# Similarity numbers as extra columns of the message products, and one block-diagonal distance product for four graphs

### What does this kernel compute?

```python
def _L1_gnn_ref(x, mask, w_se, b_se, ..., w_msg, b_msg, w_ih, b_ih, w_hh, b_hh):
    ...
    s = x @ w_se.T + b_se                       # w_se is (3, 256)
    sq = jnp.sum(s * s, axis=-1)
    dist = sq[:, :, None] + sq[:, None, :] - 2.0 * jnp.einsum('bnd,bmd->bnm', s, s)
    A = jnp.exp(-dist) * mask                   # mask is the adjacency
    msg = jax.nn.relu(x @ w_msg.T + b_msg)      # w_msg is (256, 256)
    x_nmp = jnp.einsum('bnm,bmd->bnd', A, msg)
    x_in = jnp.concatenate([x_conv, x_nmp], axis=-1)
    gi = x_in @ w_ih.T + b_ih
    gh = x @ w_hh.T + b_hh
    gi_r, gi_z, gi_n = (gi[..., :d], gi[..., d:2 * d], gi[..., 2 * d:])
    gh_r, gh_z, gh_n = (gh[..., :d], gh[..., d:2 * d], gh[..., 2 * d:])
    r = jax.nn.sigmoid(gi_r + gh_r)
    z = jax.nn.sigmoid(gi_z + gh_z)
    nn_ = jnp.tanh(gi_n + r * gh_n)
    return (1.0 - z) * nn_ + z * x

x = _layernorm(x + _L1_gnn_ref(x, adj, ...), axis=-1)
```

### What does the change do?

The three weights of the similarity numbers, with a zero column, become columns 256 to 259 of the message weights, so the message products, in two halves of two graphs, give them with nodes on partitions. VectorE adds the bias, squares, and makes for each graph a 27-number left and right side of the distance (high parts, low parts, ones). TensorE transposes both sides of all four graphs at once, ahead of the last third of a gate product. ScalarE copies the left one; VectorE spreads the right one into a block-diagonal operand, and one product of 108 rows by 512 columns gives the distances of the four graphs. The similarity products, the ScalarE and VectorE operations on 27 partitions, and the four distance products are gone.

```diff
--- before.py
+++ after.py
...
-    NS = w_se.shape[-1]
+    MW = w_ms.shape[-1]
+    NS = 3
+    NR = B * 3 * 3 * NS
...
-        sq = sb("sq", [NS, T])
-        left = sb("left", [NS, T])
-        right = sb("right", [NS, T])
-        left_h = sb("left_h", [NS, T], F32R)
-        right_h = sb("right_h", [NS, T], F32R)
-        left_s = sb("left_s", [NS, T], F32R)
-        right_s = sb("right_s", [NS, T], F32R)
+        sv = sb("sv", [P, B, 2, NS])
+        left = sb("left", [P, B, 3, 3 * NS], F32R)
+        right = sb("right", [P, B, 3, 3 * NS], F32R)
+        left_t = sb("left_t", [NR, P], F32R)
+        right_t = sb("right_t", [NR, B, P], F32R)
...
                 if live(3):
                     r_tanh(gg, 0)
-                if live(2):
-                    reached(act, s_s, ga + 1)
-                    reached(act, s_d, ga)
-                    nc.scalar.activation(sq[:, :], ps_s[0:NS, :], ACT.Square, bias=bs[:, 0:1]).then_inc(s_sact, 1)
-                    for side, part in ((0, left), (1, right)):
-                        nc.scalar.activation(part[:, :], ps_s[0:NS, :], ACT.Identity, bias=con[:, side:side + 1],
-                                             scale=fm[:, 3 * side + 1:3 * side + 2]).then_inc(s_sact, 1)
                 if live(4):
                     go = i - 4
                     reached(act, s_sh, go + 1)
                     for b in range(B):
                         nc.scalar.activation(yo[:, b], ps_y[:, b], ACT.Identity, bias=shift[:, b:b + 1],
                                              scale=rstd[:, b:b + 1]).then_inc(s_yo, 1)
-                if live(2):
-                    reached(act, s_mpre, 2 * ga + 2)
-                    reached(act, s_nm, KD * ga)
-                    nc.scalar.activation(mh[:, :, :], mpre[:, :, :], ACT.Relu).then_inc(s_mh, 1)
-                    for side, (row, high) in enumerate(((left, left_h), (right, right_h))):
-                        reached(act, s_lr, 2 * ga + side + 1)
-                        nc.scalar.activation(high[:, :], row[:, :], ACT.Copy).then_inc(s_lrh, 1)
                 if live(3):
                     n_tanh(gg, 0)
                 if live(2):
                     reached(act, s_t2, 2 * KD * ga)
                     for j in range(KD):
                         nc.scalar.activation(xs[:, j], xg[:, v, j], ACT.Identity, bias=shift2[:, j:j + 1]).then_inc(s_xs, 1)
+                if live(2):
+                    reached(act, s_lt, ga + 1)
+                    reached(act, s_d, ga)
+                    nc.scalar.activation(left_t[:, :], ps_s[0:NR, 0:P], ACT.Copy).then_inc(s_lrs, 1)
+                    reached(act, s_mpre, 2 * ga + 2)
+                    reached(act, s_nm, KD * ga)
+                    nc.scalar.activation(mh[:, :, :], mpre[:, :, :], ACT.Relu).then_inc(s_mh, 1)
                 if live(3):
                     z_tanh(gg, 0)
...
+            nc.gpsimd.memset(left[:, :, 1:3, 0:NS].bitcast(F32), 1.0).then_inc(s_k, 1)
+            nc.gpsimd.memset(left[:, :, 0, 0:NS].bitcast(F32), 0.0).then_inc(s_k, 1)
+            nc.gpsimd.memset(right[:, :, 0:3:2, NS:2 * NS].bitcast(F32), 1.0).then_inc(s_k, 1)
+            nc.gpsimd.memset(right[:, :, 1, NS:2 * NS].bitcast(F32), 0.0).then_inc(s_k, 1)
+            pool.wait_ge(s_k, 6)
...
+            def numbers(g, h):
+                reached(dve, s_m, 2 * g + h + 1)
+                nc.vector.tensor_tensor(sv[:, 2 * h:2 * h + 2, 1], ps_m[:, :, D:D + NS], bs_row[:, :, :], ALU.add).then_inc(s_sv, 1)
+            def messages(g, h):
+                if h == 0:
+                    reached(dve, s_ml, g)
+                nc.vector.tensor_tensor(mpre[:, 2 * h:2 * h + 2], ps_m[:, :, 0:D], bm_row[:, :, :], ALU.add).then_inc(s_mpre, 1)
+            def sides(g):
+                both = sv.rearrange("p b k n -> p b (k n)")
+                apart = right.rearrange("p b c (x n) -> p b c x n", n=NS)
+                reached(dve, s_sv, 8 * g + 2)
+                nc.vector.scalar_tensor_tensor(sv[:, :, 0], sv[:, :, 1], -1.0, sv[:, :, 1], ALU.mult, ALU.mult).then_inc(s_sv, 1)
+                reached(dve, s_lt, g)
+                reached(dve, s_sv, 8 * g + 3)
+                nc.vector.tensor_copy(left[:, :, 1, NS:3 * NS], both).then_inc(s_sv, 1)
+                nc.vector.tensor_copy(left[:, :, 2, NS:3 * NS], both)
+                for copy in (0, 2):
+                    nc.vector.tensor_copy(apart[:, :, copy, 0:3:2], sv[:, :, :, :]).then_inc(s_sv, 1)
+                reached(dve, s_sv, 8 * g + 4)
+                nc.vector.tensor_tensor(left[:, :, 0, NS:3 * NS], both, left[:, :, 1, NS:3 * NS].bitcast(F32), ALU.subtract).then_inc(s_sv, 1)
+                reached(dve, s_sv, 8 * g + 7)
+                nc.vector.tensor_copy(apart[:, :, 1, 0:3:2], left[:, :, 0, NS:3 * NS].bitcast(F32).rearrange("p b (k n) -> p b k n", n=NS)).then_inc(s_sv, 1)
...
-                    reached(dve, s_sact, 3 * ga + 3)
-                    reached(dve, s_lrs, 2 * ga)
-                    for side, row in enumerate((left, right)):
-                        nc.vector.scalar_tensor_tensor(row[:, :], sq[:, :], fm[:, 3 * side:3 * side + 1], row[:, :],
-                                                       ALU.mult, ALU.add).then_inc(s_lr, 1)
-                    if live(4):
-                        reached(dve, s_rstd, go + 1)
-                        reached(dve, s_nmean, go + 1)
-                        nc.vector.tensor_tensor(shift[:, :], nmean[:, :], rstd[:, :], ALU.mult).then_inc(s_sh, 1)
-                    reached(dve, s_m, ga + 1)
-                    reached(dve, s_ml, ga)
-                    for h in range(2):
-                        nc.vector.tensor_tensor(mpre[:, 2 * h:2 * h + 2], ps_m[:, h].rearrange("p (b d) -> p b d", b=2),
-                                                bm_row[:, :, :], ALU.add).then_inc(s_mpre, 1)
-                elif live(4):
+                    numbers(ga, 0)
+                    messages(ga, 0)
+                if live(4):
                     reached(dve, s_rstd, go + 1)
                     reached(dve, s_nmean, go + 1)
                     nc.vector.tensor_tensor(shift[:, :], nmean[:, :], rstd[:, :], ALU.mult).then_inc(s_sh, 1)
                 if live(3):
                     n_argument(gg, 0)
                 if live(2):
+                    numbers(ga, 1)
+                    sides(ga)
+                    messages(ga, 1)
+                    reached(dve, s_lt, ga + 1)
+                    reached(dve, s_d, ga)
+                    nc.vector.tensor_tensor(right_t[:, :, :], ps_g[0:NR, 2, 0:P].rearrange("p (o n) -> p o n", o=1).to_broadcast([NR, B, P]),
+                                            fm.rearrange("p (b o) -> p b o", o=1).to_broadcast([NR, B, P]), ALU.mult).then_inc(s_lrs, 1)
                     reached(dve, s_mh, ga + 1)
                     nc.vector.scalar_tensor_tensor(ml[:, :, :], mpre[:, :, :], 0.0, mh[:, :, :].bitcast(F32),
                                                    ALU.max, ALU.subtract).then_inc(s_ml, 1)
-                    for side, (row, high, stacked) in enumerate(((left, left_h, left_s), (right, right_h, right_s))):
-
-                        reached(dve, s_lrh, 2 * ga + side + 1)
-                        reached(dve, s_d, ga)
-                        nc.vector.scalar_tensor_tensor(stacked[:, :], high[:, :].bitcast(F32), mlow[:, side:side + 1], row[:, :],
-                                                       ALU.mult, ALU.add).then_inc(s_lrs, 1)
                 if live(3):
                     result(gg, w, 0)
...
-            def gate(bank, v, which, j, own, inputs, sums_of=None):
+            def gate(bank, v, which, j, own, inputs, sums_of=None, ahead_of_last=None):
                 cols = slice(which * D + j * P, which * D + j * P + P)
                 out = ps_g[:, bank, :]
                     terms.append(((lambda k: wi_h[:, KD + k, cols]), (lambda k: wi_l[:, KD + k, cols]), nh, nl, (s_nl, 1)))
                     terms.append(((lambda k: wi_h[:, k, cols]), (lambda k: wi_l[:, k, cols]), ch, cl, (s_cl, KD)))
                 count, total = 0, 3 * KD * len(terms)
-                for w_high, w_low, high, low, made in terms:
+                for n, (w_high, w_low, high, low, made) in enumerate(terms):
+                    if ahead_of_last is not None and n == len(terms) - 1:
+                        ahead_of_last()
                     if made is not None and sums_of is not None:
...
-                if live(2):
-                    reached(pe, s_xl, ga + 1)
-                    reached(pe, s_ea, ga)
-                    products(ps_s[0:NS, :], [(ws_h[:, k, :], ws_l[:, k, :], xh[:, v, k], xl[:, v, k]) for k in range(KD)]).then_inc(s_s, 1)
-
-                    reached(pe, s_t2, 2 * KD * ga)
-                    for b in range(B):
+                def messages(h):
+                    for b in range(2 * h, 2 * h + 2):
                         cols = slice(b * P, b * P + P)
```

(122 more changed lines are left out.)

### What did one profiled run look like?

One profiled execution on the slowest core, in us unless ns is written; L12 is line 12 of the kernel. 1 busy time (PEld: TensorE's weight loads), 2 busy tenths in 40 slices (PEclk: granted clock), 3 DMA queues, 4 the chain that ended last, 5 costly groups with the idle time before them and its releaser, 6 DMA issues.

```text
span 2161.7 us, 36678 instructions
## 1 busy us (share of the span) xinstructions
PE 1971.6 (91%) x11270; PEld 1695.5 (78%) x11270; DVE 1583.6 (73%) x2837; ACT 1245.1 (58%) x2303; POOL 425.1 (20%) x370
## 2 busy tenths in 40 slices
PE   6888888887788879994999999999999999999997
PEld 5887777776688868883888888888888888888886
DVE  5999798798577766774777677777777777777674
ACT  6887687786455566663445454545454545545452
POOL 5887687685000000000000000000000000000000
PEclk9999999998899989996999999999999999999999
DMA  4556566555322268884212121212122121212110
GB/s 145 204 200 209 192 225 218 198 207 218 91 82 79 72 207 263 255 265 152 76 52 92 46 91 45 91 46 90 60 77 77 59 81 55 88 49 91 62 40 20
DMA packets 174943, 263.25 MB, mean 122 GB/s; under 512 B 13250, under 2 KB 125608, under 8 KB 170632
## 3 DMA queue, kind: packets, MB, share of 16 engines
q1 hardware_dynamic: 174856, 262.29, 35.9%
HBM read 174.16 MB, written 88.08 MB: 121 GB/s over the span
## 4 chain that ended last, share of the span: by engine, by line
PE 51%; issue 1%; DVE 1%; DMA 1%; ACT 1%; SPq 0%; POOLq 0%; POOL 0%; ACTq 0%; DVEq 0%
PE c_ps_g L1431 37%; PE c_ps_m L1412 4%; PE c_ps_s L1412 2%; PE c_ps_m L1440 2%; PE c_ps_y L1466 1%; PE c_ps_m L1442 1%; PE c_ps_y L1510 1%; PE c_ps_m L1510 1%; PE c_ps_s L1494 1%; PE c_ps_m L1441 1%; DMA c_yf<-y_spec 1%; PE c_ps_m L1511 0%; PE c_ps_y L1511 0%; DVE c_wi_l L1377 0%; ACT c_yo L1143 0%
## 5 line engine op out<-in xcount | busy, mean ns | idle before, releaser
L1215 POOL TENSOR_TENSOR c_rstd<-c_var_eps,c_neg_half 128x4 f32<-128x4 f32 x32 | 32.2, 1008 | 1131.7 <-DVE c_var_eps L1331 1131.7
L1431 PE MATMUL c_ps_g<-c_xh,c_wh_l 128*128 128x512 f32 x384 | 155.3, 405 | 0.0
L1431 PE MATMUL c_ps_g<-c_nh,c_wi_l 128*128 128x512 f32 x384 | 153.3, 399 | 0.0
L1431 PE MATMUL c_ps_g<-c_xl,c_wh_h 128*128 128x512 f32 x384 | 151.8, 395 | 0.0
L1431 PE MATMUL c_ps_g<-c_xh,c_wh_h 128*128 128x512 f32 x384 | 151.7, 395 | 0.0
L1431 PE MATMUL c_ps_g<-c_ch,c_wi_l 128*128 128x512 f32 x384 | 151.6, 395 | 0.0
L1431 PE MATMUL c_ps_g<-c_ch,c_wi_h 128*128 128x512 f32 x384 | 151.6, 395 | 0.0
L1431 PE MATMUL c_ps_g<-c_nh,c_wi_h 128*128 128x512 f32 x384 | 151.5, 395 | 0.0
L1431 PE MATMUL c_ps_g<-c_cl,c_wi_h 128*128 128x512 f32 x384 | 151.5, 395 | 0.0
L1431 PE MATMUL c_ps_g<-c_nl,c_wi_h 128*128 128x512 f32 x384 | 151.5, 395 | 0.0
L837 PE MATMUL m_ps<-m_wh,m_xl 128*128 128x256 f32 (+1 forms) x406 | 131.8, 325 | 20.7 <-DVE m_wl L817 20.6
(11 more groups left out here) (228 smaller groups left out, 6658.9 us busy)
## 6 DMA issues: line engine op xcount, KB each, us to landing
w_spec<-a_spec SPq DMA_DIRECT2D x32, 1088.0 KB, 11.0
m_w<-w_spec SPq DMA_DIRECT2D x34, 1024.0 KB, 7.5
a_xt<-in_x_t SPq DMA_DIRECT2D x64, 256.0 KB
a_xn<-in_x_n SPq DMA_DIRECT2D x64, 256.0 KB, 9.4
x_t<-a_x1t SPq DMA_DIRECT2D x64, 256.0 KB, 9.5
s_x<-x_t SPq DMA_DIRECT2D x64, 256.0 KB, 3.0
y_spec<-m_y SPq DMA_DIRECT2D x64, 256.0 KB, 5.6
c_x<-x_t SPq DMA_DIRECT2D x32, 512.0 KB, 4.1
```

Source lines behind the costliest of these rows:

```text
L1431: last = nc.tensor.matmul(out, stationary, moving, start=(count == 0), stop=(count == total - 1))
```

### How fast was the old version?

| what | before |
|---|---|
| time, median of 3 runs | 2163.93 us (2160.73 to 2166.66) |
| the profiled execution: its own time, its span | 2163.51 us, 2161.7 us |
| TensorE (PE) matmuls busy | 1971.6 us, 91% |
| VectorE (DVE) busy | 1583.6 us, 73% |
| ScalarE (ACT) busy | 1245.1 us, 58% |
| GpSimd (POOL) busy | 425.1 us, 20% |
| mean granted clock of TensorE | 0.97 of full speed |
| from one group to the next in the GRU stage | 35.2 us (GpSimd's one operation of a group, 1.01 us, and the 34.20 us of idle time before it) |

### What did the forecast say?

TensorE's unbroken matmul queue in the GRU stage was taken as the bound: 2.05 us out less 0.50 us in, about 1.5 us a group, 48 us in all, less 2 us for exposed waits, giving 2118 us, range 2108 to 2142.

### Faster or slower?

The kernel now needs 2.4% less time.

The kernel after takes 2111.95 us (median of 4 runs, 2109.49 to 2112.74) against 2162.75 us (4 runs, 2160.73 to 2166.66) for the kernel before: a measured ratio of 0.9758, 95% interval 0.9742 to 0.9774, faster by about 51 us.

A forecast was written before the change was run, and what follows sets the result against it.

The forecast's parts named there:

- The relief of ScalarE and VectorE, left out of the sum: GRU stage: the other engines idle between TensorE's matmuls, so only time taken from TensorE's queue counted; no size given.
- The similarity products, forecast at 1.46 us: Six 27-row products ahead of each group's first message product, removed from TensorE's queue: 1.46 us a group saved.
- the extra columns, forecast at 0.04 us: 4 more columns on 24 message products that take 2.82 us for 256 columns: 0.04 us a group added.
- The distances, forecast as 0.59 us out and 0.23 us in: Each group: four distance products removed, 0.59 us; one of 512 columns added, about 0.23 us, the pitch of the six.
- The waits, forecast as covered: TensorE's new waits for message sums, similarity numbers and copies look covered by its other work; 2 us in all exposed.
- VectorE's small operations on the similarity numbers: Ten or so at about 0.16 us each, some 2 us with waits, ending near 1608.4, before transposes near 1609.1.
- The 2 us taken off for exposed waits: Allowance over the whole kernel for new waits not hidden behind TensorE's work: 2 us less gain.
- The count: GRU stage: 32 groups of four graphs, each about 1.5 us shorter, 48 us in all.

### Why was the prediction right?

The prediction named TensorE's full queue as what bounds the stage, took the change as what it takes out of that queue, and forecast 2118 us (2108 to 2142). Measured: 2111.95 us, a gain of 51 us where 46 us were forecast.

**The main cause.** The six similarity products and the four distance products left TensorE's queue, which is never empty in this stage: PE is busy for 300 of 300 us in both kernels. So each group came 1.73 us sooner, 33.49 us after the last in place of 35.22 us. Putting six products with a result of 27 rows back on TensorE alone, where the similarity products stood and all else as changed, took the kernel from 2112 us to 2155.5 us and the period of a group from 33.49 to 34.87 us. Cutting the one distance product back into four that contract over 27 rows (which then compute only a part of the distances) took the period to 34.03 us and the kernel to 2128.6 us, beside a kernel before at 2168 us, so 0.9812 of it in place of 0.9758. These are 1.38 and 0.54 us a group. Against them stand 0.23 us for two transposes and 0.06 us for the four extra columns, for a net 1.63 us of the measured 1.73 us.

**The relief of ScalarE and VectorE, left out of the sum: right.** With five ScalarE copies and four VectorE operations a group put back where those engines idle, 3.0 and 2.5 us a group, the kernel took 2111.0 us.

**The similarity products, forecast at 1.46 us: nearly right.** They took 1.46 us by their starts, but 0.08 us of it was the price of standing first behind the eight transposes, which the first message product now pays. For the same reason the extra columns, forecast at 0.04 us, show as 0.14 us: 0.08 us moved there, and 0.06 us is theirs.

**The distances, forecast as 0.59 us out and 0.23 us in: the term that was mis-sized.** It was worth 0.54 us, not 0.36 us. The prediction read only the stretch from the first distance product to the next gate product. The rest lay outside it, in the row ahead (0.26 us in place of 0.17 us) and the row behind (0.34 us in place of 0.23 us), where in the traces a product that contracts over 27 rows doesn't overlap with its neighbours: its weight load and the next one start only with their products. A single 512-column product costs 0.38 us a group more with 27 rows than with 108, though it does a quarter of the arithmetic. Four products of 108 rows cost only 0.20 us more than one. So in the kernel before more of the price was the 27-row form than the number of products. The form's own share in the stretch is 0.18 to 0.19 us for one product and for four. The similarity products, which contract over all 128 rows and whose 27 is the height of the result, show no such price: they start 0.23 us apart. The Trainium skill, "TensorEngine Tiling (Array Packing)", section "Key Properties", says that a change of the tiling mode drains TensorE. No trace shows the mode, so that this is the cause is not shown; if 27 rows run in another mode than 96 or 128, then the loads that start only with their product, and a price that is the same for one product and for four, agree with it. The Trainium skill's page "TensorE: Matmul & The Clock Gate", section "Why this matters for your kernels", has a single product over 32 rows take the same time as one over 128. Here the 27-row one took 0.43 us from start to start against 0.24 us for one of 108, so between products of full height the measurement decides.

**The waits, forecast as covered: right, with more room.** VectorE's small operations on the similarity numbers were put at about 2 us and took 1.13 us, because independent ones start 0.08 us apart though each shows 0.17 us; only dependent ones are 0.2 us apart. So they end 1.45 us before TensorE comes to the transposes, not 0.7 us, and the copies behind the transposes end 1.67 us before the distance product. The 2 us taken off for exposed waits did not occur. But nothing takes up a wait beyond that margin: with the transposes 2.8 us earlier in the queue, TensorE waited and the same work took 2155.5 us, 1.43 us more a group.

**The count.** 1.73 us over 30 full periods is 52 us; the forecast's 1.5 us times 32, less 2, is 46 us. That 32 was counted where 30 periods are full made up, by luck, for 3 us of what the terms were short. About 0.09 us of the 1.73 us is in none of these terms: the 108 gate products of a group stand 0.2325 us apart after and 0.2333 us before, at the same granted clock of 1.00. In the kernel with six products back and in the one with the other engines loaded they stand as close as in the kernel after, so neither TensorE's nor the others' load explains it. This stays open.

### What carries over to other kernels?

When an engine's queue never idles, price a change by the starts of its instructions, and read the rows on both sides of what is removed: here the four distance products cost 0.35 us net in their own stretch and 0.20 us more in the two rows around it. In such a queue small products can be worth folding into a neighbour as extra columns (six products of 1.38 us for 0.06 us) or stacking to full height even with zeros: one product of 108 rows by 512 columns, three quarters of its right side zero, beat four compact ones of 27 rows by 0.54 us. Then place what the new form needs so far behind its inputs that the engine never asks too early; here 2.8 us in the queue decided over 1.43 of the 1.73 us.

### What did the hardware show that was not expected?

- A product over 27 rows between products over 96 and 128 rows costs 0.38 us a group more than one over 108 rows with the same 512 columns: its weight load starts with it instead of 0.11 us ahead, and the next product's starts with that product instead of 0.23 us ahead. Of this, 0.18 to 0.19 us stands in the product's own stretch and is the same for four products in a row as for one. Heights between 27 and 96 rows were not measured.
- After eight float32 transposes, the next product takes 0.08 us more to the following start, in both forms seen: 0.31 us in place of 0.23 us for one of 512 columns, 0.20 us in place of 0.12 us for one of 260.
- Two single transposes in the stream take 0.11 and 0.03 us to the next start, and the gate product behind them 0.32 us in place of 0.23 us: of the 0.23 us that the two cost, 0.09 us shows in the row behind them.
